# Sparse attention in groups of two heads, scores in fp32r with two parts and masked corners, in place of groups of four in bf16 with three parts

**Trace summary.** The page is one execution under the profiler, slowest core; times in us unless marked ns, Lnnn a source line. Parts: engine busy times, 40 slices in busy tenths (PEclk is TensorE's granted clock), DMA queues, the critical chain, the costliest instruction groups (busy, mean ns, idle before and its releaser), DMA issues. The chain is left out here.

```text
span 1537.0 us, 38621 instructions
## 1 busy us (share of the span) xinstructions
PE 1313.7 (85%) x13812; PEld 977.0 (64%) x13812; DVE 1066.1 (69%) x2034; ACT 789.3 (51%) x1198; POOL 762.1 (50%) x967
## 2 busy tenths in 40 slices
PE   7899457988888688769888798479999999999997
PEld 6788414544444454435444455368999999999986
DVE  4975556655555455446555562279999999999996
ACT  4556202554444344335444457356666666666664
POOL 2675641323222222213222233269888888888875
PEclk9999756999998899979998999779999999999999
DMA  7788899655687636873668700322222221222210
GB/s 246 243 286 280 222 131 118 84 83 86 92 109 113 82 55 96 108 97 59 95 96 108 106 19 20 103 79 60 64 66 69 69 69 62 63 68 69 69 36 28
DMA packets 170231, 154.20 MB, mean 100 GB/s; under 512 B 80240, under 2 KB 156656, under 8 KB 170096
## 3 DMA queue, kind: packets, MB, share of 16 engines
q1 hardware_dynamic: 170096, 152.31, 48.7%
HBM read 89.66 MB, written 52.63 MB: 93 GB/s over the span
## 5 line engine op out<-in xcount | busy, mean ns | idle before, releaser
L816 DVE TENSOR_REDUCE at_mx<-at_max_ps 128x2 f32<-128x384 f32 x512 | 277.8, 557 | 260.3 <-PE at_max_ps L656 221.2
L779 ACT ACTIVATE at_prob<-at_exp_ps 128x1024 f32<-128x1024 f32 x256 | 258.4, 1030 | 314.3 <-PE at_exp_ps L686 313.6
L615 POOL TENSOR_TENSOR at_tick<-at_one 128x1 f32<-128x1 f32 x80 | 15.4, 193 | 538.8 <-ACT at_prob L779 465.6
L656 PE MATMUL at_max_ps<-at_ks,at_qs 128*64 128x192 bf16 (+1 forms) x2048 | 192.7, 279 | 72.5 <-DMA at_qs<-at_zero 37.6
L686 PE MATMUL at_exp_ps<-at_qs,at_ks 128*128 128x256 bf16 (+1 forms) x1280 | 166.1, 263 | 31.1 <-issue 28.4
L656 PEld LDWEIGHTS at_max_ps<-at_ks,at_qs 128*64 128x64 bf16 x2048 | 80.0, 116 | 172.7 <-issue 113.4
L712 PE MATMUL at_o_ps<-at_prob,at_vals 128*17 128x256 f32 (+1 forms) x2560 | 161.5, 348 | 8.9 <-issue 6.8
L686 PEld LDWEIGHTS at_exp_ps<-at_qs,at_ks 128*128 128x128 bf16 x1280 | 112.9, 101 | 79.9 <-issue 46.8
L1092 PE MATMUL fi_gu_ps<-fi_wgu_hi,fi_ax_hi 128*128 128x512 f32 (+1 forms) x384 | 144.6, 376 | 1.8 <-DVE fi_h L1275 1.8
L1093 PE MATMUL fi_gu_ps<-fi_wgu_hi,fi_ax_lo 128*128 128x512 f32 (+1 forms) x384 | 144.3, 376 | 0.0
L1094 PE MATMUL fi_gu_ps<-fi_wgu_lo,fi_ax_hi 128*128 128x512 f32 (+1 forms) x384 | 144.0, 375 | 0.0
(11 more groups left out here) (159 smaller groups left out, 3221.1 us busy)
## 6 DMA issues: line engine op xcount, KB each, us to landing
parts<-pr_part SPq DMA_DIRECT2D x96, 256.0 KB, 2.5
at_qs<-parts SPq DMA_DIRECT2D x96, 256.0 KB
at_ks<-parts SPq DMA_DIRECT2D x96, 256.0 KB
fi_x_kept<-fi_x SPq DMA_DIRECT2D x64, 136.0 KB, 2.0
pr_x_in<-in_L_attn_x_dram SPq DMA_DIRECT2D x16, 512.0 KB, 4.6
v_scr<-pr_v_out SPq DMA_DIRECT2D x16, 512.0 KB, 3.4
attn_scr<-at_attn SPq DMA_DIRECT2D x64, 128.0 KB, 2.1
fi_a_in<-attn_scr SPq DMA_DIRECT2D x64, 128.0 KB, 2.0
```

The costliest lines, as they stand in the source:

```text
L656: last = pe.matmul(out[rows, i * WIN:i * WIN + cols], q[:, qb * BLK:(qb + 1) * BLK], k[:, first:first + cols], start=True, stop=True)
L779: act.activation(prob[c % 2][:, j], exp_ps[u % 2][:], ACT.Exp, scale=SCALE).then_inc(exp_done, 1)
L816: dve.tensor_reduce(mx[buf][:, j * PAIRS + 2 * w:j * PAIRS + 2 * w + 2], max_ps[v % 2][:, 0:2 * WIN].rearrange("p (i k) -> p i k", i=2), A ...
```

**Timings so far.**

| what | before |
|---|---|
| time, median of 3 runs | 1545.9 us (1540.93 to 1548.98) |
| the profiled execution's own time | 1538.75 us |
| its span | 1537.0 us |
| TensorE matmul busy | 1313.7 us (85%) |
| TensorE weight load busy | 977.0 us (64%) |
| VectorE busy | 1066.1 us (69%) |
| ScalarE busy | 789.3 us (51%) |
| GpSimd busy | 762.1 us (50%) |
| mean granted TensorE clock | 0.916 |

**Reference program.**

```python
att0 = einsum('bhqd,bhkd->bhqk', qb[:, :, 0], k) * scale          # block 0: all keys
out0 = einsum('bhqk,bhkd->bhqd', softmax(att0), v)
widx = stack([bi, bi - 1, minimum(bi + 1, nb - 1)], axis=1)       # the others: 3 blocks of keys
att = einsum('bhnqd,bhnwkd->bhnqwk', qb[:, :, 1:], kb[:, :, widx]) * scale
att = where(valid, att, -inf)                                     # the last block has no right neighbour
outw = einsum('bhnqwk,bhnwkd->bhnqd', softmax(att), vb[:, :, widx])
...
x = layernorm(x + (out @ Wo + bo)); x = layernorm(x + ffn(x))
```

**Modification.** Groups have two heads instead of four, so there are 32. q and k are split in two fp32r parts, high and low, with three products of parts, in 48 rows per head; the two heads stand in the two halves of the partitions. Keys of both heads are one stationary tile; queries are spread by GpSimd so that a head's columns hold zeros in the other head's rows. A unit of maxima has 64 queries of two heads on 128 rows, and 20 units make a group. Four further rows of marks add -2^100 to the scores of the corners, in place of GpSimd's clearing. Products with the values stay fp32. In each of five steps of a group TensorE issues two units of exponents, then three to six units of maxima in one run, then products. The last unit of a group's 16 windows of maxima holds one block. Projection stores two fp32 parts and the values already in attention's layout; the attention output is stored in a layout by group, which the last stage reads in pieces of 32 numbers.

```diff
-GH = 4
+GH = 2
 HG = HEADS // GH
 GROUPS = B * HG
 GROWS = GH * DH
 PAIRS = N // (2 * BLK)
-
-Q_PART = (0, 0, 0, 1, 1, 2)
-K_PART = (0, 1, 2, 0, 1, 0)
-SROWS = len(Q_PART) * DH
-MROWS = 2
+VC = DH + 1
+
+Q_PART = (0, 1, 0)
+K_PART = (0, 0, 1)
...
+                        dve.scalar_tensor_tensor(part_lo[:, t.odd, c], qk_ps[:, c], bias[:, c:c + 1],
+                                                 part_hi[:, t.odd, c].bitcast(F32), ALU.add, ALU.subtract
+                                                 ).then_inc(lo_done, 1)
...
+    UNITS, MAXES, CH = 10, 20, 2
...
+    M_AT = len(Q_PART) * DH
+    MARK_AT = M_AT + 2
+    MARKS = 4
+    HROWS = P // GH
+    UNSEEN = -2.0 ** 100
...
+        q_in = [sb(f"q_in{i}", [P, N], F32) for i in range(BUFS)]
+        qs = [sb(f"qs{i}", [P, NBLK, GH, BLK], F32R) for i in range(BUFS)]
+        ks = [sb(f"ks{i}", [P, N + 2 * BLK], F32R) for i in range(BUFS)]
         vals = [sb(f"vals{i}", [P, PAIRS + 1, GH, VC], F32) for i in range(BUFS)]
-        prob = [sb(f"prob{i}", [P, GH, 2 * CP * P], F32) for i in range(2)]
...
+            def load_q(g, buf):
+                wait(sp, q_spread, (g - BUFS + 1) * GH)
                 if isinstance(g, int) and g < BUFS:
-                    sp.wait_ge(q_preset, g + 1)
-                    sp.wait_ge(preset, PRESETS)
-
-                sp.dma_start(qs[buf][SROWS:SROWS + MROWS],
-                             zero[:].rearrange("r (o n) -> r o n", o=1).broadcast_to([MROWS, GH, N])
-                             ).then_inc(qk_in[buf], 16)
...
-            def clear(a, keep):
-
-                base, mult = (BLK - 1, -1) if keep == "low" else (-BLK, 1)
-                pool.affine_select(out=a, in_=a, compare_op=ALU.is_ge, fill=0.0, base=base,
-                                   pattern=[[0, a.shape[1]], [0, BLK]],
-                                   channel_multiplier=mult).then_inc(cornered, 1)
...
+            def mark_blocks(a, base, fill):
+
+                pool.affine_select(out=by_four(a), in_=by_four(a), compare_op=ALU.not_equal, fill=fill, base=base,
+                                   pattern=[[0, NBLK // MARKS], [1, MARKS], [0, BLK]],
+                                   channel_multiplier=-1).then_inc(patterns, 1)
...
+            mark_blocks(q_marks, 0, 1.0)
...
+            mark_blocks(k_marks, -2, UNSEEN)
+            pool.wait_ge(patterns, 6)
+            mark_blocks(k_marks, 2, UNSEEN)
...
+            def spread(g, buf, turn):
+
+                pool.wait_ge(q_loaded[buf], (turn + 1) * 16 * QK_LOADS)
+                wait(pool, exp_full, (g - BUFS + 1) * UNITS)
+                wait(pool, q_spread, g * GH)
+                for j in range(GH):
+                    rows = slice(j * HROWS, (j + 1) * HROWS)
+                    pool.tensor_copy(qs[buf][rows, :, j], q_in[buf][rows].rearrange("p (b i) -> p b i", i=BLK)
+                                     ).then_inc(q_spread, 1)
+
...
             def max_unit(g, buf, turn, v):
 
-
-                j, w = v // 10, v % 10
                 if v == 0:
+                    pe.wait_ge(q_spread, (g + 1) * GH)
+                    pe.wait_ge(k_loaded[buf], (turn + 1) * (16 * QK_LOADS))
                     if isinstance(g, int) and g < BUFS:
-                        pe.wait_ge(buf_preset[g], BUF_PRESETS)
-                    pe.wait_ge(qk_in[buf], (turn + 1) * (16 * QK_LOADS))
-                wait(pe, max_taken, g * AU + v - 1)
-                out = max_ps[v % 2]
-                q, k = qs[buf][:, j], ks[buf][:, j, BLK:BLK + N]
-
-                if w < 8:
+                        pe.wait_ge(marked[buf], 16 * MARK_LOADS)
+                wait(pe, max_taken, g * MAXES + v - 1)
+                out, q, k = max_ps[v % 2], qs[buf], ks[buf]
+                if v < WINDOWS:
                     for i in range(2):
-                        p = 2 * w + i
-                        for half in range(2):
-                            rows = slice(half * BLK, (half + 1) * BLK)
-                            qb = 2 * p + half
-                            first = max(qb - 1, 0) * BLK
-                            cols = min(WIN, N - first)
-                            last = pe.matmul(out[rows, i * WIN:i * WIN + cols], q[:, qb * BLK:(qb + 1) * BLK],
-                                             k[:, first:first + cols], start=True, stop=True)
-                            if cols < WIN:
-                                last = pe.matmul(out[rows, i * WIN + cols:(i + 1) * WIN],
-                                                 q[:, qb * BLK:(qb + 1) * BLK],
-                                                 k[:, N - WIN + cols:N], start=True, stop=True)
+                        qb = 2 * v + 1 + i
+                        n = min(WIN, N - (qb - 1) * BLK)
+                        if n > BLK:
+                            last = pe.matmul(out[:, i * WIN:i * WIN + n], q[:, qb].rearrange("p j i -> p (j i)"),
+                                             k[:, qb * BLK:qb * BLK + n], start=True, stop=True)
                 else:
-                    for half in range(2):
-                        first = half * (N // 2) + (w - 8) * 512
-                        last = pe.matmul(out[half * BLK:(half + 1) * BLK, :], q[:, 0:BLK],
-                                         k[:, first:first + 512], start=True, stop=True)
+                    first = BLK + (v - WINDOWS) * 512
+                    last = pe.matmul(out[:], q[:, 0].rearrange("p j i -> p (j i)"), k[:, first:first + 512], start=True, stop=True)
                 last.then_inc(max_full, 1)
 
             def exp_unit(g, buf, u):
 
-
-                c, j = u // GH - 1, u % GH
                 if u == 0:
-                    pe.wait_ge(m_in, (g + 1) * 32)
-                    pe.wait_ge(m0_in, (g + 1) * 32)
-                wait(pe, exp_done, g * BU + u - 1)
-                out = exp_ps[u % 2]
-                q, k = qs[buf][:, j], ks[buf][:, j]
-                if c < 0:
-                    for t in range(1, PAIRS + 1):
-                        last = pe.matmul(out[:, (t - 1) * BLK:t * BLK], k[:, t * P:(t + 1) * P],
-                                         q[:, 0:BLK], start=True, stop=True)
+                    pe.wait_ge(m_in, (g + 1) * 16 * M_LOADS)
+                wait(pe, exp_done, g * UNITS + u - 1)
+                q, k = qs[buf], ks[buf]
+                def scores(at, t, first, n):
+                    return pe.matmul(exp_ps[u % 2][:, at:at + n * P], k[:, t * P:(t + 1) * P],
+                                     q[:, first:first + n].rearrange("p b j i -> p (b j i)"), start=True, stop=True)
+                if u < 2:
+                    for i in range(8):
+                        last = scores(i * P, 8 * u + 1 + i, 0, 1)
+                elif u == 2:
+                    scores(0, 8, 14, 4)
+                    scores(512, 0, 0, 2)
+                    last = scores(768, PAIRS, NBLK - 2, 2)
                 else:
-                    for off, col, first, n in TILES_OF_CHUNK:
-                        t, query = c * CP + off, c * CP * P + first
-                        last = pe.matmul(out[:, col:col + n], k[:, t * P:(t + 1) * P],
-                                         q[:, query:query + n], start=True, stop=True)
+                    scores(0, u - 2, 2 * (u - 3), 4)
+                    last = scores(512, u + 6, 2 * (u + 5), 4)
                 last.then_inc(exp_full, 1)
 
-            def values(g, buf, c, first, until):
-
-                terms = [(vals[buf], c * CP + off, prob[c % 2], slice(col, col + n), slice(query, query + n))
-                         for off, col, query, n in TILES_OF_CHUNK]
-                firsts = 0
-                if c == 0:
-                    firsts = E_TERMS
-                    terms = [(vals[buf], t, prob0, slice((t - 1) * BLK, t * BLK), slice(0, BLK))
-                             for t in range(1, PAIRS + 1)] + terms
-                if first == 0:
-                    wait(pe, o_copied, g * CH + c)
-                    if c == 0:
-                        pe.wait_ge(v_built, V_BUILDS * (g + 1))
-                        pe.wait_ge(preset, PRESETS)
-                        pe.wait_ge(cornered, g * CLEARS + 1)
-                if first == firsts:
-                    pe.wait_ge(cornered, g * CLEARS + 1 + (c + 1) * CORNERS)
-                for n in range(first, until):
-                    v, t, pr, src, dst = terms[n]
+            def value(buf, half, j, t, u, src, dst, first, last_):
+                quad = 32 * (GH * half + j)
+                return pe.matmul(o_ps[quad:quad + VC, dst * BLK:(dst + src.stop - src.start) * BLK],
+                                 vals[buf][:, t, j], blocks[:, u, src, j], start=first, stop=last_,
+                                 skip_group_check=True)
+            def values_first(g, buf, turn, u):
+                pe.wait_ge(exp_done, g * UNITS + u + 1)
+                if u == 0:
+                    wait(pe, o_copied, g * CH)
```

(216 more changed lines are left out.)

369 lines of the change are left out of this document (144 added, 225 removed).

**Forecast.** TensorE bounds attention: 28 to 29 us a group, 32 groups 900 to 930 us against 750; with waits for maxima and some clock gain, net about +180 us. Predicted 1725 us, between 1600 and 1960; slower 0.83.

**Effect.** New time over old: 1.0236, so slower.

The changed kernel took 1581.58 us (median of 4 runs, 1581.42 to 1583.67) beside 1546.12 us for the old one: a ratio of 1.0236, 95% interval 1.0208 to 1.0265. It is slower by 2.4%, about 35 us. The spans of the profiled executions differ by 42.5 us, 1579.5 against 1537.0.

What follows compares the result with a forecast made beforehand.

Steps and rivals of the forecast that it cites:

- the price of an fp32r matmul: Attention on TensorE: about 400 ns for 512 columns, 281 for 256, each with a weight load, taken from the projection.
- exponents: Attention, TensorE: score matmuls for exponents, 15x400 + 2x281 + 16x222 = 10.1 us per group of two heads.
- maxima: Attention, TensorE: score matmuls for maxima, 31x251 + 4x400 = 9.4 us per group of two heads.
- products: Attention, TensorE: products keep their form, the first block's fill two of four column strips; 7 to 8 us a group.
- transposes: Attention, TensorE: transposes add 1.6 us per group of two heads.
- a lower rate under 256 columns: Opposite risk, attention on TensorE: fp32r under 256 columns runs at a lower rate; the kernel then ends near 2000 us.
- the straight line: Estimate for fp32r matmuls from the projection's 512 and 256 columns: 251 ns for 192 columns, 222 for 128.
- The forecast's own counter-case: Attention: weight loads hide, 512 columns take half of 400 ns, group 21 us, kernel near 1460; chance of faster 0.13.
- the run of maxima: Attention: maxima issued together go at VectorE's pace with two buffers, costing 1 or 2 us a group.
- the old kernel's own stalls: Attention, TensorE: no gain counted for these; only the clock, below full in the old stage, may give some back.
- What the forecast left alone rightly: VectorE's work per head stays (557 ns a maximum), projection and second half roughly alone, GpSimd not the limit.

**Why the prediction was wrong.**

**What was forecast.** Slower, 1725 us between 1600 and 1960. The direction was right; the loss was 35 us instead of 180, and the time lies below the range. That the direction was right was luck: the forecast had TensorE's work grow by about 5 us for two heads, it grew by 1.0, and the loss came from waits that the forecast held to be small.

**The step that failed: the price of an fp32r matmul.** The prediction took 400 ns for 512 columns and 281 for 256 from the mean durations of the projection's matmuls, as the cost of each with its weight load, and drew a line through them down to 192 and 128 columns. These are latencies of matmuls that overlap, not spacings. TensorE's timeline of the same matmuls, in the changed kernel (the old one's are alike):

```profile
174.02 0.28 PE L291 MATMUL pr_v_ps<-pr_w_lo,pr_xT_hi 128*128 128x256 f32 x1
174.14 0.39 PE L283 MATMUL pr_qk_ps<-pr_xT_hi,pr_w_hi 128*128 128x512 f32 x1
174.37 0.39 PE L283 MATMUL pr_qk_ps<-pr_xT_lo,pr_w_hi 128*128 128x512 f32 x1
174.60 0.40 PE L283 MATMUL pr_qk_ps<-pr_xT_hi,pr_w_lo 128*128 128x512 f32 x1
```

Each lasts 0.39 us, yet they start 0.23 us apart, and those of 256 columns 0.12 apart, with weight loads of 190 ns hidden behind them. The busy column of a line did not warn, because three lines take turns and each counts in full the time that it shares with the others: the three qk lines and three v lines of the old projection sum to 264 us in a stage of 180. The sum across the lines was the check that was not made. The Trainium skill, "TensorE: Matmul & The Clock Gate", section "Single matmul latency", gives (398 + N)/2.4 ns for a single bf16 matmul at full clock, 379 for 512 columns, and section "Back-to-back issue gap" N/2.4 + 2.5, 216: the trace of these fp32r matmuls is near both, 390 and 230, and they are two different things. That section of the Trainium skill puts a stream with a weight load for each matmul at about 131 ns for 512 columns; the trace does not agree, since such a stream went at 230.

In the attention stage TensorE was busy 20.2 us a group of two heads, not 28 to 29. Term by term, by the distance between starts with waits left out, from 400 to 900 us: exponents 6.0 instead of 10.1, maxima 7.5 instead of 9.4, products 5.9 instead of 7 to 8, transposes 0.7 instead of 1.6. The other risk that the forecast named, a lower rate under 256 columns, did not bring its price: sixteen matmuls of 128 columns with new weights took 1.84 us to the next start, 115 ns each, where the straight line gave 222. They were no cheaper than 256 columns either (0.12 us), so something other than the columns sets the pace there; what does is not shown. The forecast's own counter-case, that weight loads hide and a group takes 21 us, was right on the matmuls; its 1460 us left out the waits.

**A term named but too small: the run of maxima.** The forecast put at 1 or 2 us a group what it costs to issue all maxima together; it measured 3.9 (81.4 us in 20.7 groups). TensorE fills two PSUM buffers in 0.67 us, then waits for VectorE, which normalises first and then needs 0.55 us a unit.

**A term put at nothing: the old kernel's own stalls.** Between 233 and 930 us TensorE stood 113 us for nothing that the profile shows, 3.8 us for two heads. The change ended that; the forecast counted no such gain beyond a clock that "may give some back".

**What the forecast left alone rightly.** VectorE's maxima (551 ns against 557) and the last stage are unchanged, and GpSimd was not the limit.

**The main cause of the measured outcome.** Per two heads the changed kernel is 0.92 us longer, 24.15 against 23.23. TensorE's work rose by 1.0 us (19.2 at a granted clock of 0.89, 20.2 at 0.98). The old kernel's 3.8 us of stalls without a named releaser, during instruction fetches, ended; the waits of the maxima for VectorE, 3.8 us, took their place. In the settled middle this comes out even (24.1 and 24.2 us); the loss stands at the ends of the stage, the largest part, 19.6 of 42.5 us, in the last, where the old kernel stalls no more and the changed one still waits. These waits are what turned the change into a loss. With VectorE's reductions cut short and TensorE's order untouched the changed kernel took 1482.7 us, 4.0% under the old one. With all work kept and only the score matmuls of the exponents set between the maxima it took 1516.0 us, 1.9% under the old one. With the maxima set between products instead, they waited for nothing and the kernel still took 1547.9 us, 0.9% over the old one: each change between matmuls of 128 and of 17 stationary columns cost about 0.1 us, and there were 30 more of them in a group.

**Where the fetch stalls went.** TensorE's matmul and weight-load records of a loop body of three groups come to 1,326 in the changed kernel and to 3,582 in the old one. The first is fetched once: no packet on the instruction queue stands between 385 and 977 us. With nine groups in the body, 3,978 records, the packets came back (78 instead of 29), with them two stalls of 4 to 5 us at each jump back, and the kernel took 1611.0 us. The old kernel has two such stalls at each of its two jumps back, 22 of the 92 us of such stalls from 400 to 900 us. The Trainium skill, "Runtime: NRT & Kernel Launch", section "Instruction fetch mechanics", gives TensorE room for 2,048 instructions, refilled in blocks of 256, and says that a taken branch to a block outside a window of two blocks stalls. The trace agrees that a jump back can stall; it is in line with the 2,048, with 1,326 records that stay and 3,582 that do not, but not with two blocks, since 1,326 records are more than five. The Trainium skill also calls straight-line fetching mostly hidden: so it was in the changed kernel with the long body, but not in the old one, whose other 70 us of stalls stand inside straight code. That part of the old stalls was not isolated and stays open.

**What to carry to other kernels.**

Price a matmul by the distance between starts in a timeline (at full clock and with new weights, fp32r matmuls started 0.23 us apart at 512 columns and 0.11 to 0.12 at 256, 192 and 128), or by the busy time of all lines of a stage taken as one, never by its mean duration or by one line of several that take turns. When one engine feeds another through two buffers, put between two units work of the feeding engine that has the same shape, so that the wait is filled without a change of shape; products of another shape filled the same wait of 3.9 us and gave 2.9 of it back. Count the instructions of a loop body: here, a body that was not fetched again saved about 2% (1581.6 us against 1611.0), and no busy time shows it.

**What the runs showed that was not expected.**

- The cost of alternating shapes on TensorE: two fp32r maxima of 192 columns and eight records of products with 17 stationary columns take 0.95 us as a pair in turns (starts at 501.76 and 502.71), about 0.1 us a change more than in runs, and the profile books it as busy time.
- A jump back to a loop start that has to be fetched again cost two stalls of 4.95 and 4.10 us, and the clock behind them was 0.50 instead of 1.00, so that the first sixteen matmuls started 0.21 us apart instead of 0.11 to 0.12.
- TensorE's granted clock in attention went from 0.89 to 0.99 when the long stalls ended, though the idle time was about the same (90 and 84 of 500 us): most of the old kernel's idle time stands in stretches of 2 to 8 us, and no wait of the changed one lasts over 0.9.
